# Attention among slices in halves of heads, with Wq Wk^T as one matrix and the softmax division in the last copy

## The edit

The keys' and queries' matrices are multiplied once, `qk = Wq Wk^T`, and each head's logits are `(qk^T tok)` against `tok`. The 512 columns are worked in two halves of four heads, one half copied out of PSUM by VectorE and the other by ScalarE. The exponentials go on undivided; the division by their sum is a per-partition scale in the last copy of `vp`. Two heads' outputs are laid on a diagonal (`pairs`, cleared by GpSimd), so that one matmul with 128 rows of `W_out` makes two heads' `vp`. The biases are added first into a PSUM region that a matmul with zeros opens. The rows of the output are in the same block, so their loads and the sums `x2 + b_out` need not wait for a block's end.

```diff
-        self.wo = room[0:SD, 1536:1536 + SH * D].rearrange("p (h n) -> p h n", h=SH)
+        self.wo = room[:, 1536:1536 + 4 * D].rearrange("p (s n) -> p s n", s=4)
...
-            slice_sums(c, swT, std, tables, p_sum, bank)
-            slice_attention(c, vp, tables, p_sum, bank)
-        output(c, swT, std, vp)
+        slice_sums(c, swT, std, tables, p_sum, bank)
+        attention_and_output(c, swT, std, tables, p_sum, bank)
...
+            def _(pool):
+                nc.gpsimd.memset(none[:], 0.0)
+                nc.gpsimd.memset(pairs[:], 0.0).then_inc(cleared, 1)
...
+            def _(dve):
...
+                step(V.tensor_tensor(part[:], shift[:, :, 1], inv[:], ALU.mult))
+                step(V.scalar_tensor_tensor(out=drop[:], in0=shift[:, :, 0], scalar=-1.0, in1=inv[:], op0=ALU.mult,
+                                            op1=ALU.mult))
+                for s in range(2):
+                    step(V.tensor_scalar(mean[:, s, :], p_sum[s][:, 0:D], shift[:, s, 0:1], inv[:, s:s + 1], ALU.subtract,
+                                         ALU.mult))
+                dve.wait_ge(p_step, pp("meanT"))
+                step(V.tensor_copy(meanT[:, 0, :], bank[0][:]))
...
+                for i, (half, n) in enumerate(((a, "a"), (b, "b"))):
+                    these = slice(4 * i, 4 * i + 4)
+                    dve.wait_ge(p_step, pp(f"lg_{n}"))
+                    step(V.tensor_reduce(top[:, these], heads(lg_at[i][0:SG, 0:HALF]), AX.X, ALU.max))
+                    after(f"top_{n}")
+                    step(V.tensor_tensor(heads(lg[:, half]), heads(lg_at[i][0:SG, 0:HALF]),
+                                         top[:, these].unsqueeze(2).broadcast_to([SG, 4, SG]), ALU.subtract))
+                dve.wait_ge(p_step, pp("exT_a"))
+                step(V.tensor_copy(exT[:, a], exT_at[0][0:SG, 0:HALF]))
+                dve.wait_ge(a_step, ac("ex_b"))
+                step(V.tensor_reduce(tot[:], heads(ex[:]), AX.X, ALU.add))
...
+                for s in (0, 2):
+                    dve.wait_ge(p_step, pp(f"vp{s}"))
+                    step(V.tensor_scalar(vp[:, s, :], vp_at[s][:, 0:D], itot[:, s:s + 1], None, ALU.mult))
...
+            def _(act):
...
+                step(A(mean[:, 2, :], p_sum[2][:, 0:D], ACT.Identity, bias=drop[:, 2:3], scale=inv[:, 2:3]))
+                act.wait_ge(p_step, pp("share"))
+                step(A(share[:], bank[2][0:1, :], ACT.Copy))
+                step(A(mean[:, 3, :], p_sum[3][:, 0:D], ACT.Identity, bias=drop[:, 3:4], scale=inv[:, 3:4]))
+                act.wait_ge(p_step, pp("meanT"))
+                step(A(meanT[:, 1, :], bank[1][:], ACT.Copy))
...
+                for half, n in ((a, "a"), (b, "b")):
+                    act.wait_ge(v_step, dv(f"low_{n}"))
+                    step(A(ex[:, half], lg[:, half], ACT.Exp, scale=float(SD) ** -0.5))
+                act.wait_ge(p_step, pp("v"))
+                step(A(v[:], p_sum[2][0:SG, :], ACT.Copy))
...
+                for s in (1, 3):
+                    act.wait_ge(p_step, pp(f"vp{s}"))
+                    step(A(vp[:, s, :], vp_at[s][:, 0:D], ACT.Identity, scale=itot[:, s:s + 1]))
...
+                def biases(half):
+                    M(tok_at[half][0:SD, 0:HALF], none[:, 0:SD], none[:, 0:HALF], start=True, stop=False)
+                    for h in range(4 * half, 4 * half + 4):
+                        M(tok_at[half][0:SD, in_half[h]], bfx[:, at[h]], share[:, at[h]], start=False, stop=False)
...
+                pe.wait_ge(tables.in_room, 16 * 7)
+                T(bank[3][0:SD, 0:SD], wq, c.ident[0:SD, 0:SD])
+                step(T(bank[3][0:SD, SD:2 * SD], wk, c.ident[0:SD, 0:SD]))
+                pe.wait_ge(a_step, ac("qkT"))
+                step(M(bank[3][0:SD, 2 * SD:3 * SD], qkT[:, 0:SD], qkT[:, SD:2 * SD], start=True, stop=True))
...
+                    step(M(u_at[i][0:SD, 0:HALF], qk[:], tokT[:, half], start=True, stop=True))
...
+                        m = M(lg_at[i][0:SG, in_half[h]], uT[:, at[h]], tokT[:, at[h]], start=True, stop=True)
...
+                for h in range(SH):
+                    m = M(p_sum[2][0:SG, at[h]], tokT[:, at[h]], wv, start=True, stop=True)
+                step(m)
...
+                    step(M(vp_at[s][:, 0:D], pairs[:, s, :], wo[:, s, :], start=True, stop=True))
+                pe.wait_ge(v_step, dv("vp2"))
+                pe.wait_ge(a_step, ac("vp3"))
+                for j in range(NT):
...
```

More of the change, by code:

```diff
@@ L1510, in load @@
             sp.dma_start(t, d[n]).then_inc(self.in_room, 16)
-        sp.dma_start(self.wo, d["W_out"].rearrange("(h c) n -> c h n", c=SD)).then_inc(self.in_room, 16)
+        sp.dma_start(self.wo, d["W_out"].rearrange("(s p) n -> p s n", p=P)).then_inc(self.in_room, 16)
 def slice_block(c):
@@ L1518, in slice_block, with attention_and_output @@
         std = ctx.enter_context(nc.sbuf_tensor("std", [P, NT], F32))
[L1519 to L1523, removed]
-            slice_sums(c, swT, std, tables, p_sum, bank)
-            slice_attention(c, vp, tables, p_sum, bank)
-        output(c, swT, std, vp)
-def slice_attention(c, vp, tables, p_sum, bank):
+        p_sum = [ctx.enter_context(nc.psum_tensor(f"p_sum{i}", [P, 512], F32)) for i in range(4)]
+        bank = [ctx.enter_context(nc.psum_tensor(f"bank{i}", [P, 512], F32)) for i in range(4)]
+        tables = SliceTables(nc, ctx, c.acc)
+        slice_sums(c, swT, std, tables, p_sum, bank)
+        attention_and_output(c, swT, std, tables, p_sum, bank)
+def attention_and_output(c, swT, std, tables, p_sum, bank):
     nc, d = c.nc, c.d
@@ L1534, in sb, with ring @@
             return ctx.enter_context(nc.sbuf_tensor(name, shape, dt))
+        def ring(name, n):
+            return [sb(f"{name}{i}", [P, D]) for i in range(n)]
         wfx, bfx, wq, wk, wv, wo = tables.wfx, tables.bfx, tables.wq, tables.wk, tables.wv, tables.wo
-        soft = sb("soft", [P, 4, 1])
-        inv = sb("ainv", [P, 4, 1])
+        vp = sb("vp", [P, 4, D])
+        soft = sb("soft", [P, 4])
+        inv = sb("ainv", [P, 4])
+        part = sb("apart", [P, 4])
+        drop = sb("adrop", [P, 4])
@@ L1539, in slice_attention @@
         shift = sb("ashift", [P, 4, 2])
-        mean = sb("amean", [P, 4, D + 1])
+        mean = sb("amean", [P, 4, D])
         meanT = sb("ameanT", [P, 2, INNER])
         share = sb("share", [1, INNER])
[L1543 to L1546, removed]
@@ L1549, in slice_attention @@
-        DV = ["shift", "soft", "inv", "mean", "meanT", "share", "tokT", "qT", "kT", "v", "top", "low", "tot", "itot", "pr",
-              "prT", "oT", "vp"]
-        PE = ["meanT", "tokT", "qT", "kT", "v", "lg", "prT", "oT", "vp"]
+        qkT = sb("qkT", [SD, 2 * SD])
+        qk = sb("qk", [SD, SD])
+        tokT, uT, v, lg, ex, exT = (sb(n, [SD, INNER]) for n in ("tokT", "uT", "v", "lg", "aex", "exT"))
+        pairs = sb("pairs", [P, 4, P])
+        none = sb("none", [1, INNER])
+        top, tot = (sb(n, [SG, SH]) for n in ("atop", "atot"))
@@ new lines, in attention_and_output @@
+        itot = sb("aitot", [P, 4])
+        x2, xb, y = ring("x2_", 4), ring("xb", 2), ring("y", 2)
+        v_step, p_step, a_step, cleared, xb_ready, y_done, y_ready = sems(
+            nc, ctx, "a_v", "a_p", "a_a", "a_cleared", "xb_ready", "y_done", "y_ready")
+        loaded = sems(nc, ctx, *(f"x2_in{i}" for i in range(4)))
+        stored = sems(nc, ctx, "y_stored0", "y_stored1")
+        DV = ["shift", "soft", "inv", "part", "drop", "mean0", "mean1", "meanT0", "tokT_a", "uT_a", "top_a", "low_a",
+              "top_b", "low_b", "exT_a", "tot", "itot", "pairs_a", "vp0", "vp2"]
@@ L1553, in dv, with ac @@
+        AC = ["qkT", "qk", "mean2", "share", "mean3", "meanT1", "tokT_b", "uT_b", "ex_a", "ex_b", "v", "exT_b", "pairs_b",
+              "vp1", "vp3"]
+        PE = ["qkT", "qk", "share", "meanT", "tokT_a", "tokT_b", "uT_a", "uT_b", "lg_a", "lg_b", "v", "exT_a", "exT_b",
+              "oT_a", "oT_b", "vp0", "vp1", "vp2", "vp3"]
         def dv(n):
             return DV.index(n) + 1
+        def ac(n):
+            return AC.index(n) + 1
         def pp(n):
             return PE.index(n) + 1
-        def heads(t):
-            return t[:].rearrange("p (h g) -> p h g", h=SH)
@@ L1562, in slice_attention @@
[L1562 to L1643, removed]
-                    i = M(bank[1][0:SD, at[h]], v[:, at[h]], prT[:, at[h]], start=True, stop=True)
-                i.then_inc(p_step, 1)
-                pe.wait_ge(v_step, dv("oT"))
-                for h in range(SH):
-                    i = M(p_sum[h // 2][0:SG, (h % 2) * D:(h % 2 + 1) * D], oT[:, at[h]], wo[:, h, :], start=True, stop=True)
-                i.then_inc(p_step, 1)
@@ L1652, in output @@
-def output(c, swT, std, vp):
-    nc, d = c.nc, c.d
-    with ExitStack() as ctx:
-        def ring(name, n):
-            return [ctx.enter_context(nc.sbuf_tensor(f"{name}{i}", [P, D], F32)) for i in range(n)]
-        x2, xb, y = ring("x2_", 4), ring("xb", 2), ring("y", 2)
```

(185 more changed lines are left out.)

## What the kernel has to compute

```python
slice_weights = softmax((x_mid @ W_slice + b_slice) / temp)        # 8 heads, 6250 rows, 64 slices
slice_norm = slice_weights.sum(axis=2)
slice_token = einsum('bhnc,bhng->bhgc', fx_mid, slice_weights)     # fx_mid = x @ W_fx + b_fx
slice_token = slice_token / (slice_norm[..., None] + 1e-05)
q, k, v = slice_token @ W_q, slice_token @ W_k, slice_token @ W_v
attn = softmax(einsum('bhgc,bhkc->bhgk', q, k) * D ** -0.5)
out_slice = einsum('bhgk,bhkc->bhgc', attn, v)
out_x = einsum('bhgc,bhng->bhnc', out_slice, slice_weights)
return out_x @ W_out + b_out                                       # added to x
```

## Baseline

| | before |
|---|---|
| median of 3 runs | 3181.43 us (3179.81 to 3183.15) |
| the profiled execution's own time | 3181.07 us |
| its span in the trace | 3179.3 us |
| busy over the span | PE 70%, DVE 69%, POOL 59%, ACT 32% |
| mean granted TensorE clock | 0.796 |

### One profiled run, no edit

How to read it: one execution, slowest core, us unless ns; L and a number is a source line. 1 busy time by engine, 2 the same in 40 slices (tenths; PEclk the granted TensorE clock), 3 DMA queues, 4 the chain that set the end, 5 groups by cost and what they waited for, 6 DMA issues and landing times. The chain is left out here.

```text
span 3179.3 us, 59326 instructions
## 1 busy us (share of the span) xinstructions
PE 2209.9 (70%) x10982; PEld 1799.2 (57%) x10982; DVE 2184.8 (69%) x8210; ACT 1028.7 (32%) x2703; POOL 1868.6 (59%) x1977
## 2 busy tenths in 40 slices
PE   2899996266666666666682456666666666679979
PEld 2566664155556655556561355655555555556658
DVE  2677774477777777777762577777777777777732
ACT  0355553133333333333340233333333333344410
POOL 0122222777777777777727777777777777524423
PEclk7899998577777777776786687777777777789979
DMA  6111112444444444444414444444444444312104
GB/s 128 31 47 45 43 46 67 126 113 112 112 112 111 111 112 113 111 113 112 110 45 131 112 112 112 112 113 112 113 111 113 112 113 112 79 60 74 43 21 142
DMA packets 178799, 303.40 MB, mean 95 GB/s; under 512 B 55647, under 2 KB 121441, under 8 KB 178066
## 3 DMA queue, kind: packets, MB, share of 16 engines
q0 software_dynamic: 84864, 228.80, 26.9%
q1 hardware_dynamic: 92434, 72.56, 7.9%
q10 hardware_dynamic: 1280, 0.01, 0.0%
HBM read 268.12 MB, written 33.08 MB: 95 GB/s over the span
## 5 line engine op out<-in xcount | busy, mean ns | idle before, releaser
L811 POOL DMA_INDIRECT rows<-table,idx_now x1664 | 1579.7, 949 | 506.9 <-issue 472.2
L1144 PE MATMUL p_part<-window,scaled 128*128 128x128 f32 x6656 | 1242.2, 352 | 231.3 <-DVE scaled L953 163.6
L1144 PEld LDWEIGHTS p_part<-window,scaled 128*128 128x128 f32 x6656 | 1107.3, 254 | 326.1 <-ACT acc L1071 177.0
L1071 ACT ACTIVATE acc<-p_part 128x254 f32 x1664 | 638.5, 384 | 1203.6 <-PE p_part L1144 1109.1
L953 DVE TENSOR_TENSOR scaled<-rows,p_w 128x512 f32<-128x512 f32 x832 | 565.7, 680 | 56.1 <-ACT fades L1057 54.3
L963 DVE SCALAR_TENSOR_TENSOR acc<-acc,fades,p_part 128x1 f32 x3328 | 556.5, 208 | 16.0 <-ACT acc L1071 7.7
L949 DVE TENSOR_TENSOR window<-p_w,rel 128x256 f32<-128x256 f32 x832 | 349.4, 420 | 121.8 <-PE p_part L1144 82.1
L1095 PE MATMUL p_e<-ident,el 128*128 128x128 f32 x52 | 20.6, 397 | 344.3 <-ACT el L1047 344.3
L474 POOL DMA_INDIRECT er_start<-fe,start_i x49 | 49.3, 1006 | 308.0 <-DVE fe L559 308.0
L1095 PEld LDWEIGHTS p_e<-ident,el 128*128 128x128 f32 x52 | 8.7, 167 | 353.1 <-issue 353.1
L840 DVE TENSOR_TENSOR e<-p_e,er_now 128x128 f32<-128x128 f32 x52 | 15.2, 292 | 265.6 <-PE p_e L1095 265.6
(11 more groups left out here) (242 smaller groups left out, 2477.5 us busy)
## 6 DMA issues: line engine op xcount, KB each, us to landing
rows<-table,idx_now POOLq DMA_INDIRECT x1664
table<-fe SPq DMA_DIRECT2D x98, 132.0 KB, 1.8
x_rows<-xm SPq DMA_DIRECT2D x49, 128.0 KB, 1.7
x<-x_rows SPq DMA_DIRECT2D x49, 128.0 KB, 2.2
x<-in_x SPq DMA_DIRECT2D x48, 128.0 KB, 2.1
jx<-in_x SPq DMA_DIRECT2D x48, 128.0 KB, 2.2
out<-y SPq DMA_DIRECT2D x48, 128.0 KB, 1.7
dst_i<-in_dst_seq SPq DMA_DIRECT2D x52, 65.0 KB
```

Source lines behind the costliest of these rows:

```text
L811: nc.gpsimd.indirect_dma_start(out=rows[q][:, s, :], out_offset=None, in_=d[f"table{layer}"], in_offset=bass.IndirectOffsetOnAxis(ap=idx_n ...
L1071: A(c.acc[:, :, bass.ds(at[s % 8] + 1, P - 1)], p_part[s % RING][:, 0:2 * P].rearrange("p (a n) -> p a n", a=2)[:, :, 1:P], ACT.Copy).then ...
L1144: m = M(p_part[s % RING][:, a * P:(a + 1) * P], scaled[:, at, s % 2, a * P:(a + 1) * P], window[:, at, s % 2, :], start=True, stop=True)
```

## Measured

Change in run time: -0.75%.

| | before | after |
|---|---|---|
| median of 4 runs each | 3182.04 us (3179.81 to 3183.15) | 3159.19 us (3153.62 to 3160.35) |
| the profiled execution's own time | 3181.07 us | 3160.35 us |
| its span | 3179.3 us | 3158.6 us |

The ratio is 0.9925, with a 95% interval from 0.9909 to 0.9941: the new kernel is faster by 22.85 us between the medians, 19 to 29 us by the interval (0.0059 and 0.0091 of 3182). The profiled executions differ by 20.7 us.

What follows compares the result with a forecast made beforehand. No engine is full: a dependent TensorE and VectorE chain of 43.4 us, then 86.8 us of row matmuls, set the end. Pieces of 9.5, 4, 4.5 and 4 us sum to 22, a gain of 21.4: 3160 us, between 3154 and 3167.

Steps and rivals of the forecast that it cites:

- The chain sets the end: First copy of the shift to first row matmul: 43.4 us of one dependent chain; nearly every us taken comes off the total.
- Means and tokens: First copy of the shift to the copy of the tokens: 15.8 us before, estimated 9.5 us with two zero matmuls added.
- Tokens to exponentials: Copy of the tokens to the exponentials: 9.4 us before, 4 us forecast by one early product and halves overlapping copies with matmuls.
- Exponentials to projections: Exponentials to last head outputs: 7.1 us before, 4.5 us forecast without the normalising multiply, sums off the path, v in TensorE's queue.
- projections to rows: Output projections to the rows: 11.2 us before, 4 us forecast, with 8 instructions for 16 and one scaled copy exposed.
- The rows keep their 86.8 us: Row matmuls after the stage: still 86.8 us; loads start earlier, but the first result waited for TensorE.
- the 22 us forecast: First copy of the shift to first row matmul: the pieces sum to 22 us against 43.4, a gain of 21.4.
- rows at the lower clock: Rival: TensorE leaves the shorter stage at the lower level; 50 us more half-speed rows lose 25 us, 3185 us; slower 0.03.
- The low end of the range: Whole kernel: 3154 us if TensorE keeps its full clock through the stage.

## Looking back

### Why the prediction was right

The forecast was 3160 us, between 3154 and 3167, and faster; measured were 3159.19 us against 3182.04 us. The main cause is that TensorE no longer waits in the attention among slices: that stage fell from 43.39 to 23.94 us, TensorE's idle time in it from 16.06 to 1.68 us and its matmul time from 27.33 to 22.26 us, at a mean granted clock of 0.57 in both traces. That the waits, not the clock, make the difference is borne out by the same two kernels with TensorE held idle for some 10 us ahead of the stage: it then waited 2.23 us in the new one and 16.09 us in the old one, at clocks of 0.70 and 0.50.

- **The chain sets the end, and the rows follow it without a break.** The prediction took every microsecond of the stage as one of the total. This held: 19.45 us from the stage, 1.86 us from the rows and a start 0.61 us later make the 20.7 us by which the two profiled spans differ.
- **Means and tokens, 15.8 to 9.5 us.** Measured 9.50 us, from the first copy to the first half of the tokens. With this part alone put back as before, the stage took 29.70 us, 5.76 us more, at a clock of 0.55 against 0.57, the largest price found at a nearly equal mean clock. The forecast held that the bias matmuls lie under the wait for the last mean. They do not: that mean was ready at 3047.94 us, but a zero matmul and the first half's biases stood ahead of it in TensorE's queue, began at 3047.92 us and held back its turning until 3049.82 us. So the 9.5 us, which the prediction does not break down, came out right in part by luck. Of the 5.76 us, 1.24 lie ahead of the first token matmul (7.49 us after the first copy, 8.73 us as before) and 4.52 in the tokens (3.61 us without biases among them, 8.13 us with them). How much is owed to the earlier means and how much to the biases set apart was not run alone.
- **Tokens to exponentials, 9.4 to 4 us.** Here a term was mis-sized: it took 5.35 us. The step at fault is the price put on halves that let copies overlap matmuls. They do, but TensorE took its work in the order of the program: the first half's tokens were copied at 3054.76 us, and the product with the qk matrix began at 3055.94 us, when the second half's tokens were done. TensorE was also busy for all 5.35 us, at a clock of 0.50, so its own work at that clock is longer than the 4 us forecast; whether another order would gain anything was not run. In the same kernel with TensorE held idle ahead of the stage, where the clock rose to 0.91 to 1.00 for its last 2.8 us, this piece took 4.61 us.
- **Exponentials to projections, 7.1 to 4.5 us, and projections to rows, 11.2 to 4 us.** Measured 4.65 and 4.44 us. With the operations of before put back (two products, division on the path, projections by heads), still in halves on two engines, the stage took 25.83 us at a mean clock of 0.71. That is 1.9 us more than the new kernel's 23.94 us at 0.57, and 5.2 us more than the 20.64 us at 0.70 that the new kernel took after TensorE had been held idle.
- **The rows keep their 86.8 us.** They took 84.92 us. With the rows in a block of their own, and the loads as late as before, they took 84.92 us too, so the loads have no part in it, as the prediction held. The clock was granted at 1.00 from the first row where it was 0.50 before. This 1.86 us made up for the 1.94 us that the stage was over the 22 us forecast: part of the closeness is two errors that cancel.
- **No one part carries the gain.** One could have read the diff as "two engines instead of one". In one piece, with VectorE making the copies, the stage was only 2.5 us longer at a nearly equal mean clock (26.45 us at 0.58, with TensorE held idle ahead of it, against 23.94 us at 0.57). The staging (halves on two engines), the dropped operations and the first part (means and tokens), each put back alone, cost 2.5 to 2.9, 3.8 to 5.2 and 5.76 us by such pairs of nearly equal mean clock. Their sum is at most 13.9 of 19.45 us, and it counts some work twice, since putting back the first or the last moves the means to VectorE. So by this pairing at least 5.6 us are not lost by putting back any one of them. Whether there one part stands in for another, or the rest lies in pieces that no run put back (the v product ahead of the logits, VectorE's waits for its own results in the later steps), stays open; no two parts were put back together.
- **The rival of the prediction, rows at the lower clock,** did not occur in the new kernel. With the stage in one piece the rows did start at 0.50 and took 87.07 us, 2.15 us more, far from the 25 us that it needed. The low end of the range asked for the full clock through the stage; in the traced run the clock stood at 0.50 from 3048 to 3066 us.

What stays open is how much of the median's 22.85 us beyond the spans' 20.7 us is clock: one run of the new kernel took 3153.62 us, at a mean clock of 0.805 instead of 0.795 to 0.799, and its stage was not seen.

### What to carry to other kernels

In a stage of small dependent steps, compare TensorE's busy time with the length of the stage before anything else: 16 of 43 us were waits here, and several modest changes together filled them, where none of the three put back alone cost more than 7.1 us in any comparison. Look where the second half's work stands in TensorE's queue: here the first half waited 1.18 us behind it (another order was not run). Before pricing a part of a stage of some 25 us, read its mean granted clock and where in the stage it changed: the same instructions took 20.64 us at 0.70 and 23.94 us at 0.57, more than the staging was worth. TensorE's idle time in the stage changed far less between such runs (5.47 and 5.28 us in one piece, 3.79 and 3.78 us with the old operations).

### What the runs showed of the hardware

- A busy TensorE did not always get its full clock. In the new kernel it was granted 0.50 (1.2 of 2.4 GHz) in stretches where TensorE was busy 4.33 of 4.33, 5.35 of 5.35 and 4.48 of 4.65 us, most of its instructions there of 64 columns. The Trainium skill, "TensorE: Matmul & The Clock Gate", section "What's actually happening", says that "activity releases the throttle"; these stretches do not agree with that in so plain a form. The same instructions after 10.3 us of idle time were granted 0.50 for 12 us and then 0.91 to 1.00 to the end of the stage.
- Bias matmuls of 1 row set among weight matmuls of 128 rows cost time. With them after each head's weight matmuls, the 48 instructions took 8.13 us at 0.50, 0.17 us each. In the new kernel the 32 weight instructions in one run took 3.61 us, 0.11 us each, and the 16 bias instructions in two runs 1.06 and 1.05 us, also at 0.50: 5.72 us for the same 48. What in the change from one to the other costs the 2.4 us was not separated.
- Where the rows began at 1.00 they took 84.92 to 85.12 us (four traces), where they began at 0.50 they took 86.78 to 87.85 us (six traces). The new stage was followed by 1.00 each time it was traced (three), the stage of before by 0.50 (two).
- VectorE's first step after the copies of the shift (`soft`, 4 columns) took 0.57 us in the four traces in which GpSimd cleared `pairs` beside it, and ended 0.03 to 0.04 us after the clearing; in the six traces without that it took 0.17 us. It is on the chain, so the new kernel loses 0.40 us there; clearing earlier was not run by itself.
